# Shifted tables copied in two pieces, and the node features loaded from another queue

## What was changed

The load of the node features `xs` is issued by ScalarE after its wait for the destination ids, where SyncE issued it after the tail of the weights. Each shifted table's copy of 127 partitions becomes one of 112 and one of 15, and TensorE's wait counts six transfers.

```diff
@@ scalar
             a.wait_ge(dst_in, 48)
+            a.dma_start(xs[:, :, :], x.rearrange("(b p) f -> p b f", p=P)).then_inc(x_in, 16)
             act(tab_d, dst_t, ACT.Copy, bias=-float(MID)).then_inc(dst_table, 1)
@@ tensor
                     if half == 1:
-                        pe.wait_ge(tables_shifted, 64)
+                        pe.wait_ge(tables_shifted, 96)
                         t_d, t_s = tab_d2, tab_s2
@@ sync
             sp.dma_start(wtail[0:1, 0:TAIL], weights[FULL * ROW:].rearrange("(p n) -> p n", p=1)).then_inc(tail_in, 16)
-            sp.dma_start(xs[:, :, :], x.rearrange("(b p) f -> p b f", p=P)).then_inc(x_in, 16)
             sp.wait_ge(dst_in, 48)
             sp.wait_ge(tail_in, 16)
@@ shift
-                sp.dma_start(to[0:127, :], table[1:128, :]).then_inc(tables_shifted, 16)
+                sp.dma_start(to[0:112, :], table[1:113, :]).then_inc(tables_shifted, 16)
+                sp.dma_start(to[112:127, :], table[113:128, :]).then_inc(tables_shifted, 16)
                 sp.dma_start(to[127:128, 0:whole], table[0:1, ROW:]).then_inc(tables_shifted, 16)
```

## The program it belongs to

```python
h = jnp.maximum(_layernorm(x), 0.0)
deg = segment_sum(ones, src); dis = where(deg > 0, rsqrt(maximum(deg, 1)), 0)
tx1 = segment_sum(-(dis[src] * dis[dst])[:, None] * h[src], dst)
x = x + relu(h @ W[0] + tx1 @ W[1] + b)
hv = jnp.maximum(_layernorm(x), 0.0)
for t in range(2):
    act = concatenate([hv[dst], hv[src], edge_weight]) @ W_msg[t].T + b_msg[t]
    hv = gru_cell(segment_sum(act, dst), hv, W_ih[t], W_hh[t], b_ih[t], b_hh[t])
return x + hv
```

## Where the time went without the edit

| | before |
|---|---|
| time, median of 3 | 429.35 us (429.0 to 429.38) |
| the profiled execution: its time, its span | 429.82 us, 427.9 us |
| busy: TensorE, VectorE, ScalarE, GpSimd | 82%, 61%, 41%, 7% of the span |
| chain that ended last, by engine | PE 43%, DVE 40%, DMA 5%, SPq 3%, ACT 3% |

### Profiler output for the unedited kernel

One profiled execution on the slowest core, in us unless ns is written; L12 is line 12 of the kernel. 1 busy time (PEld: TensorE's weight loads), 2 busy tenths in 40 slices (PEclk: granted clock), 3 DMA queues, 4 the chain that ended last, 5 costly groups with the idle time before them and its releaser, 6 DMA issues.

```text
span 427.9 us, 8944 instructions
## 1 busy us (share of the span) xinstructions
PE 351.0 (82%) x3643; PEld 292.1 (68%) x3643; DVE 259.7 (61%) x581; ACT 176.4 (41%) x519; POOL 30.2 (7%) x55
## 2 busy tenths in 40 slices
PE   1555798878877887599978776999999999999992
PEld 0323454554444554299978766899999889999982
DVE  5651999979998999732766688323344450323333
ACT  4121699469874888521111111233233312333332
POOL 2000000000000000040112210100000110000000
PEclk9986899989999899979989998999999999999997
DMA  4213300000000000010011100100000000000001
GB/s 114 48 37 108 93 1 2 2 2 2 1 2 2 2 2 2 0 51 2 2 49 51 51 5 3 3 2 2 2 0 2 2 3 2 13 13 12 3 14 32
DMA packets 18140, 7.83 MB, mean 18 GB/s; under 512 B 11840, under 2 KB 17572, under 8 KB 18094
## 3 DMA queue, kind: packets, MB, share of 16 engines
q1 hardware_dynamic: 17422, 5.06, 4.9%
q0 software_dynamic: 672, 2.14, 1.8%
HBM read 5.92 MB, written 2.46 MB: 20 GB/s over the span
## 4 chain that ended last, share of the span: by engine, by line
PE 43%; DVE 40%; DMA 5%; SPq 3%; ACT 3%; issue 3%; POOL 2%; DVEq 0%; ACTq 0%
PE ps L926 26%; DVE phase L310 13%; DVE phase L312 8%; PE ps L911 4%; DMA phase<-phase 4%; PE ps L912 3%; PE ps L809 2%; PE ps L897 2%; POOL stage L565 2%; SPq L1019 2%; PE ps L791 1%; DVE stage L481 1%; PE ps L796 1%; DVE phase L430 1%; PE ps L899 1%
## 5 line engine op out<-in xcount | busy, mean ns | idle before, releaser
L926 PE MATMUL ps<-phase,counts 125*128 125x192 bf16 (+1 forms) x1875 | 176.1, 251 | 4.8 <-DVE phase L391 3.3
L926 PEld LDWEIGHTS ps<-phase,counts 125*128 125x128 bf16 x1875 | 165.6, 101 | 8.7 <-DVE phase L391 3.4
L809 PEld LDWEIGHTS ps<-phase 128*128 128x128 bf16 x1044 | 53.7, 112 | 61.4 <-DVE phase L312 53.5
L641 ACT ACTIVATE counts<-ps 128x900 bf16<-128x900 f32 x87 | 79.9, 919 | 35.2 <-PE ps L809 30.5
L809 PE MATMUL ps<-phase 128*128 128x75 bf16 x1044 | 66.0, 227 | 26.3 <-DVE phase L312 26.3
L310 DVE TENSOR_TENSOR phase<-stage,phase 128x1500 bf16<-128x1500 bf16 x87 | 81.1, 932 | 3.0 <-PE ps L809 2.7
L702 ACT COPY phase<-ps 128x125 f32<-128x125 f32 x75 | 19.9, 265 | 128.6 <-PE ps L897 66.5
L430 DVE TENSOR_REDUCE phase<-ps 125x256 f32<-125x768 f32 (+2 forms) x21 | 18.3, 871 | 69.6 <-PE ps L926 62.8
L312 DVE TENSOR_TENSOR phase<-phase 128x900 bf16<-128x900 bf16 x87 | 53.8, 619 | 0.0
L818 PE MATMUL ps<-counts,identb 128*128 128x450 bf16 x174 | 52.8, 387 | 0.2 <-ACT counts L641 0.2
L467 DVE TENSOR_TENSOR phase<-phase 125x256 f32<-125x256 f32 (+2 forms) x14 | 5.6, 397 | 43.0 <-ACT phase L723 43.0
(11 more groups left out here) (125 smaller groups left out, 313.8 us busy)
## 6 DMA issues: line engine op xcount, KB each, us to landing
xs<-in_x SPq DMA_DIRECT2D x1, 781.2 KB
out<-xs SPq DMA_DIRECT2D x5, 125.0 KB
phase<-phase SPq DMA_DIRECT2D x2, 222.2 KB
edge_pairs<-in_dst SPq DMA_DIRECT2D x1, 402.5 KB
edge_pairs<-in_edge_weight SPq DMA_DIRECT2D x1, 402.5 KB
edge_pairs<-in_dst SPq DMA_DIRECT2D x1, 402.0 KB
edge_pairs<-in_edge_weight SPq DMA_DIRECT2D x1, 402.0 KB
counts<-in_dst SPq DMA_DIRECT2D x1, 384.0 KB
```

Of the source, the lines that this page charges most:

```text
L641: act(counts[:, :, GD * g:GD * (g + 1)].rearrange("p b (k n) -> p b k n", k=2), ps_win[g % 2][:, :, 0:HALF * KEYS].rearrange("p k (b n) -> ...
L809: last = mm(o, hot_s[:, q, w // J, :, w % J], hot_k[:, q, w // J, :, w % J].rearrange("p (b d) -> p b d", b=NB), start=True, stop=True, sk ...
L926: last = mm(ps_sum[(t * NG + g) % 2][:, n, 0:width], counts[0:P, s, k * P:k * P + 128], parts[t % 2][0:P, s, 0:width], start=(s == 0 and n ...
```

## Expected

The prediction took TensorE's 9.07 us wait for the shifted tables, in the second half of step 1's lane sums, as the bound. Its sum was 429.35 - 9.1 = 420.3 us, range 418.7 to 423 us.

## Measured

The kernel now needs 2.7% less time.

| | before | after |
|---|---|---|
| time, median | 429.29 us (429.0 to 429.38) | 417.6 us (416.78 to 418.95) |
| ratio, with its 95% interval | | 0.9732 (0.9706 to 0.9758) |
| the profiled execution: its time, its span | 429.82 us, 427.9 us | 416.78 us, 414.9 us |
| chain that ended last: PE, DVE, DMA | 43%, 40%, 5% | 46%, 43%, 1% |

The kernel is 11.7 us faster, which is more than the wait of 9.07 us in the earlier trace rows.

What follows compares the result with a forecast made beforehand.

Steps and rivals of the forecast that it cites:

- TensorE's wait for the shifted tables bounds this stretch, and it goes as a whole: Second half of step 1's lane sums: TensorE's 9.07 us idle until the shifted tables land was to vanish entirely.
- 127 rows go over about one DMA engine, 112 are shared out: Shifted-table copies: 127 rows moved at 26 GB/s, 0.07 busy, about one engine of sixteen; 112 rows would use several.
- 15 rows use one engine and cost 2 us for both tables: Small 15-row pieces of the shifted-table copies: one DMA engine, 2 us for both tables.
- Both tables land by about 18 us: Shifted tables: issued at about 9 and 12.05 us, landed by about 18 us, before TensorE's wait at 28.0 us.
- The queue part alone would still give 7 to 8 us: Features on ScalarE's queue, copies still on one engine: begun near 9 us, landing near 29 to 30, gaining 7 to 8 us.
- ScalarE pays about 0.3 us for the issue and nobody waits for it; the features come in time: ScalarE's feature load: about 0.3 us before its first table, features issued about 1 us later, first read at 21.2 us.
- The gain is the wait of 9.1 us and nothing else: TensorE comes to it at 28.0 us, and what stands behind it costs what it did: TensorE's lane sums: arrival at the wait stays 28.0 us, later work costs the same, so the gain is 9.1 us.
- The gain is carried to the end by VectorE's one-hots: After the wait: VectorE's one-hots run back to back, so the 9.1 us gain reaches the kernel's end.

## Review

### Why the prediction was wrong

The kernel became 11.7 us faster (429.29 to 417.6 us) mainly because TensorE no longer waits 9.07 us for the shifted tables. It needs them in the second half of the lane sums, the matmuls that pick the ids of a step; the first half reads the unshifted tables. The prediction put the whole gain at this wait.

- *TensorE's wait for the shifted tables bounds this stretch, and it goes as a whole.* Right. The idle time of 9.07 us before the second half of the lane sums is zero after, and that is the main cause of the result: with the 127 rows cut into 112 and 15 alone the kernel took 418.1 us against 430.0, ratio 0.9713, as much as with both parts (0.9732).
- *127 rows go over about one DMA engine, 112 are shared out.* Right in effect. In the kernel before, the engines moved 26 GB/s at a busy share of 0.07 while the copies ran, and the last landed at 37.0 us. The 112-row pieces of 196 KB landed a median 2.9 us after their issue. The trace shows the rates, not which engine took what. The Trainium skill, page "DMA: Bandwidth & Descriptors", section "Why a DMA increments its semaphore by 16 and not by 1", says that a copy uses the largest number of engines up to 16 that divides the slowest dimension on both sides: 1 for 127 rows, 16 for 112. The rates of the trace fit that rule.
- *15 rows use one engine and cost 2 us for both tables.* They landed 3.2 us after issue (median), hardly later than the large pieces, and off the path. The 2 us were also worked out from the wrong time: 17.1 us ran from the last issue to the landing, where both tables took 21.7 us from the first issue. By the rule of the same section of the Trainium skill, 15 rows would use 15 engines; the landing times can't tell 15 from one.
- *Both tables land by about 18 us.* Right. The last piece was issued at 13.23 us, and no piece took more than 4.8 us.
- *The queue part alone would still give 7 to 8 us.* Wrong. With only the features moved to ScalarE's queue the kernel took 427.9 us, 2.15 us less. The first shift was issued 6.65 us sooner, but the tables took 26.6 us to land instead of 21.7, and a wait of 9.35 us was left. The Trainium skill, page "DMA: Bandwidth & Descriptors", section "Issuing engines are not separate DMA queues", says that transfers from different issuing engines run on the same 16 DMA engines and interleave. This run fits that, as the copies took 4.9 us longer when they were issued beside the feature load, though no row shows the engine of a transfer.
- *ScalarE pays about 0.3 us for the issue and nobody waits for it; the features come in time.* Right but for the size: it took 0.56 us in its queue, ScalarE's next scaling of the source ids started at 7.28 us (7.57 before), and it read the features at 20.83 us.
- *The gain is the wait of 9.1 us and nothing else: TensorE comes to it at 28.0 us, and what stands behind it costs what it did.* This is the step that failed, and it put the forecast of 420.3 us (418.7 to 423) above the 417.6 us measured. The term was mis-sized: the first one-hot behind the wait, VectorE's next step on the path, moved by 12.68 us in the trace, not 9.07. The work of TensorE on both sides of the wait had been put at no change, without a reason, and its clock changed both. Behind the wait, its sums had run at the 1.2 GHz to which the clock fell while it idled (granted 0.50, seven matmuls in 2.05 us); without the idle time they run at 2.4 GHz (1.13 us), 1.42 us gained. That the clock is the cause was shown by matmuls put into the wait: the seven behind it then took 1.14 us at a granted 1.00, though the clock fell again at once, so that there only 0.54 us came back. Ahead of the wait, the first half of the sums can also run at either speed, 2.07 or 1.14 us for seven matmuls. In the kernel before, that made no difference to the landing for which TensorE waited. After, it is on the path: arrival moved from 28.04 to 25.85 us. This second part is not a sure gain. A profiled execution with the pieces alone had it slow, and its one-hot moved by 10.64 us; one of the kernel after had it fast, and one of the kernel after with nine extra matmuls too, and the one-hot of the first moved by 12.68 us. By these rows, an estimate: the wait and the part behind it make 10.49 us and 418.8 us, with the parts ahead of it 416.6 us, and the four times of the kernel after lie between 416.78 and 418.95 us.
- *The gain is carried to the end by VectorE's one-hots.* Right: 12.68 us at the one-hot, 12.47 us at the first matmul of the second stage, 13.0 us in span. The medians differ by 11.7 us because the profiled execution was the fastest of the four after (416.78 against 417.6 us), and that of the kernel before was slower than its four others (429.82 against 429.29 us).

### What to carry to other kernels

Look at the partition count of a copy: 127 rows as one copy cost this kernel a wait of 9 us, 112 and 15 rows none. When a wait of several microseconds on TensorE is to go, price also the work on both sides of it: behind it matmuls that ran at half the clock, ahead of it any variation that the wait had hidden. And an earlier issue is not an earlier landing while another large load is under way: 6.65 us at the issue became 1.75 us at the landing here.

### What the runs showed that I had not expected

- The clock recorded in the early stretch doesn't fit the durations of the matmuls. In the kernel before, the record stands at 1.00 from 22.9 to 26.7 us, and yet seven matmuls of 324 columns took 2.07 us, as they did at a recorded 0.50 at 37.11 us (2.05 us); in the kernel after, and behind the filled wait, they took 1.14 us. I take it that they ran at the lower clock.

Busy time by stretch of the kernel before (start:end, length, then PE, PEld, DVE, ACT, POOL, granted clock, DMA share, GB/s):

```profile
22.90:24.90 2.00, 1.91 (x8) 1.07 (x9) 2.00 (x4) 0.12 (x2) 0.00 (x0) 1.00 0.07 24
24.90:26.70 1.80, 1.80 (x9) 0.88 (x7) 0.80 (x2) 0.00 (x0) 0.00 (x0) 1.00 0.11 33
```

- The first rise to the full speed falls at another time in another execution. By the durations it came between about 20.3 and 22.6 us in the kernel after, with the queue part alone and in both kernels with extra matmuls, and only towards 26.7 us in the kernel before and with the pieces alone; 2.6 us of extra matmuls from 14.18 us on did not bring it sooner. The Trainium skill, page "TensorE: Matmul & The Clock Gate", section "What's actually happening", says that the activity monitor runs freely and isn't reset by the start of a kernel, so that the number of slow matmuls varies between runs. The traces agree on the variation: TensorE's program is the same in the kernel before and in the one with matmuls in the wait up to the first of these, and yet the first half took 2.07 us for seven matmuls in one execution and 1.14 us in the other.
- The times with the pieces alone fall in two clusters, 417.23 and 417.37 against 418.82 and 419.43 us, and those of the kernel after with nine extra matmuls too, 417.2 and 417.31 against 418.86 and 419.31. The early or late rise explains this in part at most. Between the traces with the pieces alone and of the kernel after, the 2.04 us at the first one-hot behind the sums are 1.70 us four one-hots later and 1.36 us at the last one (162.41 against 161.05 us). The other 1.2 us of the 2.6 us between their spans (417.5 against 414.9) arise in the second stage, where the granted clock from 227 to 267 us was 0.91 against 0.96. Only one execution of each kernel was profiled, and the kernel before itself spread from 429.15 to 430.65 us in ten.
- A short idle time can also cost the clock. In the kernel after, TensorE idled 2.51 us before 32.70 us, and the clock then stood at 0.50 from 34 to 36 us; with the pieces alone it idled 2.51 us before 34.74 us, and the clock stayed at 1.00. Busy time by stretch of the kernel after:

```profile
34.00:36.00 2.00, 1.91 (x17) 1.43 (x18) 2.00 (x4) 1.30 (x4) 0.00 (x0) 0.50 0.00 0
```
